# First stage of a fused two-layer kernel rebuilt: order of loads, gate sums and row bounds, halves at its end, constant products in waits

**Profile.** One profiled execution on the slowest core, in us unless ns is written; L12 is line 12 of the kernel. 1 busy time (PEld: TensorE's weight loads), 2 busy tenths in 40 slices (PEclk: granted clock), 3 DMA queues, 4 the chain that ended last, 5 costly groups with the idle time before them and its releaser, 6 DMA issues.

```text
span 679.8 us, 15648 instructions
## 1 busy us (share of the span) xinstructions
PE 591.4 (87%) x4161; PEld 408.4 (60%) x4165; DVE 509.1 (75%) x1364; ACT 441.0 (65%) x739; POOL 372.7 (55%) x586
## 2 busy tenths in 40 slices
PE   4977885877886358999999999999999999999982
PEld 0333333765665235767777777777777777777751
DVE  4746997488878789888888888888776666666650
ACT  1566995698874556887877787777664444444430
POOL 2023662018777784666666665666665555555642
PEclk8977996889977578999999999999999999999997
DMA  7613000236665776989899989896776676556553
GB/s 219 189 41 94 1 0 1 92 103 195 196 203 182 238 228 167 218 174 198 184 199 169 198 156 192 177 137 128 145 141 111 113 112 112 112 112 113 96 91 42
DMA packets 160436, 94.80 MB, mean 139 GB/s; under 512 B 112980, under 2 KB 153572, under 8 KB 160356
## 3 DMA queue, kind: packets, MB, share of 16 engines
q1 hardware_dynamic: 146660, 75.28, 47.6%
q0 software_dynamic: 13696, 18.51, 16.0%
HBM read 44.20 MB, written 23.61 MB: 100 GB/s over the span
## 4 chain that ended last, share of the span: by engine, by line
PE 59%; DVE 15%; issue 6%; DMA 6%; POOL 5%; ACT 4%; SPq 2%; POOLq 1%; DVEq 0%; ACTq 0%
PE ps L676 30%; PE ps L687 16%; POOL rows L1497 3%; DMA out<-small 3%; DMA small<-small 3%; PE ps L570 2%; DVE big L1378 2%; PE ps L655 2%; PE ps L600 2%; PE ps L611 1%; PE ps L622 1%; DVE small L1018 1%; PE ps L728 1%; DVE big L1192 1%; PE ps L552 1%
## 5 line engine op out<-in xcount | busy, mean ns | idle before, releaser
L676 PE MATMUL ps<-big,small 128*128 x1608 | 251.8, 313 | 2.7 <-ACT big L877 1.4
L676 PEld LDWEIGHTS ps<-big,small 128*128 128x128 f16 x1608 | 156.9, 98 | 81.3 <-issue 5.0
L1535 POOL DMA_INDIRECT out<-small x67 | 110.0, 1642 | 145.7 <-DVE small L1315 132.5
L687 PE MATMUL ps<-big,small 128*128 x1139 | 137.1, 274 | 6.0 <-DVE small L1315 4.2
L687 PEld LDWEIGHTS ps<-big,small 128*128 128x128 f16 x1139 | 108.9, 98 | 19.9 <-issue 7.2
L883 ACT ACTIVATE small<-small 128x704 f16<-128x704 f32 x67 | 52.6, 785 | 80.9 <-DVE small L1290 78.9
L1306 DVE SCALAR_TENSOR_TENSOR small<-small 128x64 f16<-128x64 f32 (+1 forms) x134 | 72.4, 581 | 20.7 <-ACT small L887 20.7
L1290 DVE SCALAR_TENSOR_TENSOR small<-ps,small 128x704 f32<-128x704 f32 x67 | 63.5, 947 | 24.2 <-PE ps L676 23.5
L887 ACT ACTIVATE small<-small 128x704 f16<-128x704 f32 x67 | 59.1, 882 | 28.1 <-DVE small L1300 28.1
L1497 POOL DMA_INDIRECT rows<-small x64 | 66.2, 1034 | 18.0 <-issue 16.4
L1508 POOL TENSOR_SCALAR small<-small 128x1 f32<-128x1 f32 x67 | 73.5, 1097 | 0.0
(11 more groups left out here) (242 smaller groups left out, 1027.0 us busy)
## 6 DMA issues: line engine op xcount, KB each, us to landing
small<-rows SPq DMA_DIRECT2D x67, 130.0 KB, 2.7
big<-in_Wg SPq DMA_DIRECT2D x8, 704.0 KB, 5.3
big<-in_Wu SPq DMA_DIRECT2D x8, 704.0 KB, 6.1
big<-in_Wd SPq DMA_DIRECT2D x8, 640.0 KB, 4.8
big<-in_xT SPq DMA_DIRECT2D x8, 512.0 KB, 4.0
small<-in_xT SPq DMA_DIRECT2D x16, 256.0 KB, 4.1
out<-big SPq DMA_DIRECT2D x16, 256.0 KB, 2.7
rows<-small SPq DMA_DIRECT2D x10, 130.0 KB, 2.6
```

Source lines behind the costliest of these rows:

```text
L676: m = e.matmul(ps[:, 2 * j + h, 0:352], xsT_(t)[:, 2 * xp + k, :], bigh[:, bass.ds(o + (4 * j + 2 * wp + k) * I + 352 * h, 352)], start=(n ...
L687: m = e.matmul(ps[:, 7, 0:H], hTE_(t)[:, hc_, :], bigh[:, bass.ds(o + 8 * I + (6 * wp + c) * H, H)], start=(n == 0), stop=(n == len(terms) ...
L1535: e.indirect_dma_start(out=out[:, :], out_offset=bass.IndirectOffsetOnAxis(ap=tok_(t), axis=0), in_=yw_(t), in_offset=None, compute_op=ALU ...
```

**Old kernel.**

| what | us |
|---|---|
| median of 3 runs | 680.04 (678.82 to 687.95) |
| the profiled execution, its time | 681.44 |
| the profiled execution, its span | 679.8 |
| TensorE matmul busy | 591.4 (87%) |
| VectorE busy | 509.1 (75%) |
| ScalarE busy | 441.0 (65%) |
| GpSimd busy | 372.7 (55%) |

**Task.**

```python
c  = (x @ A[id].T) @ B[id].T + emb[id]
xq = clip(round(c / s), -128, 127) * s           # s = sigmoid(clip_x) * max|c| / 127, over all tokens
h  = quant(silu(xq @ quant(w_gate).T) * (xq @ quant(w_up).T))    # again one scale over all tokens
x1 = x + h @ quant(w_down).T
a  = x1 + relu(x1 @ W1[id2] + b1[id2]) @ W2[id2] + b2[id2]
n  = layernorm(a) * gamma[id2] + beta[id2]
cw = top-2 of softmax(n @ Wr), normalised
out = x1 + sum over e of cw[e] * (silu(n @ Wg[e]) * (n @ Wu[e])) @ Wd[e]
```

**Patch.** The loads of x for the first two batches go ahead of the gate weight's; the small loads move to ScalarE's queue. Each expansion follows its own projection. The sums over the router's weights (`column_sums`, `adapter_logits`), and the bound on the rows (`rows_bound`, `rows_scale`), which stood behind the stage or behind the product, are formed inside it; the bodies of the last two are unchanged. The last batch's maximum and the first batch's quantisation go in halves. `keep_busy` issues products of a constant matrix, whose results nobody reads, at seven places. The second down projection moves ahead of the first logits. The token numbers, one iota on GpSimd per step, become one addition on VectorE per batch.

```diff
             e.dma_start(ids[0:1, 0:8], id0).then_inc(S["ids"], 16)
             e.dma_start(ids[0:1, 8:16], id1).then_inc(S["ids"], 16)
-            load_x(0)
-            load_lora(0)
-            load_w(S["wg"], stg, wg)
-            load_x(1)
-            load_lora(1)
-            load_w(S["wu"], stu, wu)
-            for b in (2, 3):
+            for b in range(2):
                 load_x(b)
                 load_lora(b)
-            e.dma_start(WrS, Wr).then_inc(S["wr"], 16)
+            load_w(S["wg"], stg, wg)
+            for b in range(2, 4):
+                load_x(b)
+                load_lora(b)
+            load_w(S["wu"], stu, wu)
-            for k in range(2):
-                e.dma_start(cl[:, k:k + 1], clips[k].partition_broadcast(P)).then_inc(S["clip"], 16)
-            for r, v in enumerate((gam, bet)):
-                e.dma_start(gb[0:80, r, :], v.rearrange("a (u n) -> (a u) n", n=32)).then_inc(S["gb"], 16)
...
+            def keep_busy(n, bank):
+                for _ in range(n):
+                    e.matmul(ps[:, bank, :], onesb, onesb.rearrange("p (a n) -> p a n", a=1).to_broadcast([P, 4, P]), start=True, stop=True)
...
             def rank(b):
                 oh = OH[:, b % 2, :]
-                w.wait_ge("oh", b + 1)
                 w.wait_ge("pos", b)
                 w.wait_ge("xb", XB_UN)
+                if b < last:
+                    keep_busy(3, 6)
+                w.wait_ge("oh", b + 1)
...
             def logits_and_rows(s):
                 b = s // 2
-                w.wait_ge("x1T", s + 1)
                 w.wait_ge("sq", s - 1)
                 w.wait_ge("rg", RG_ALL)
                 w.wait_ge("const", POOL_TG)
                 w.wait_ge("xb", XB_UN)
+                keep_busy(4 if s else 6, 2 + 2 * (s % 2))
+                w.wait_ge("x1T", s + 1)
...
+            def column_sums():
+                w.wait_ge("rg", RG_GT)
+                w.wait_ge("const", POOL_PAD)
+                w.wait_ge("wev", 2)
+                for to, bank in ((GT, 6), (BW, 7)):
...
+            def adapter_logits():
+                w.wait_ge("rg", RG_ALL)
...
+            w.wait_ge("const", POOL_ONES)
+            keep_busy(14, 7)
             project(0)
+            expand(0)
             project(1)
-            turn(0)
-            expand(0)
-            for i in range(2, NB + 1):
-                if i < NB:
-                    project(i)
-                expand(i - 1)
-                if i == 2:
+            expand(1)
+            for i in range(2, NB):
+                project(i)
+                expand(i)
+                if i == 3:
+                    turn(0)
+                if i == 4:
                     turn(1)
+                    column_sums()
                 if i == 6:
-                    turn(2)
+                    adapter_logits()
+            w.wait_ge("w2g", 1)
+            w.wait_ge("xb", XB_SPREAD + 1)
+            turn(2)
+            keep_busy(7, 0)
             across(2)
-
+            keep_busy(8, 0)
             w.wait_ge("edge", 2)
-            w.wait_ge("rg", RG_ALL)
-            w.wait_ge("xb", XB_UN)
+            w.wait_ge("cT", 2 * NB)
             for n in range(6 * NB):
                 b, c = divmod(n, 6)
                 s = n % 4
-                w.wait_ge("xq", 2 * b + 2)
                 w.wait_ge("sil", n - 3)
                 for k in range(2):
+                    w.wait_ge("xq", (2 * b + 4 if b else 2 * k + 2))
                     m = e.matmul(ps[:, s, :], wgT[:, k, P * c:P * c + P], xq[:, b % 2, 512 * k:512 * k + 512], start=(k == 0), stop=(k == 1))
...
-            w.wait_ge(*prod_after(6 * NB - 3))
-            for b in range(NB):
-                for k in range(2):
-                    m = e.matmul(ps[0:65, 5, EC * b:EC * b + EC], LTs[:, b, 65 * k:65 * k + 65], gate_cols(k)[:, b, :],
-                                 start=(k == 0), stop=(k == 1))
-            m.then_inc(S["rgp"], 1)
+            w.wait_ge("sil", 6 * NB - 3)
+            keep_busy(16, 0)
+            w.wait_ge(*prod_after(6 * NB - 1))
             across(KX + 2)
+            keep_busy(18, 0)

             for i in range(1, 17):
+                if i == 2:
+                    dense_down(1)
                 if i >= 2:
                     logits_and_rows(i - 2)
                     adapter_in(i - 2)
-                if i <= ST:
+                if i <= ST and i != 2:
                     dense_down(i - 1)
                 if i >= 2:
                     adapter_out(i - 2)
...
                 w.wait_ge(f"in{b}", 64)
                 for k in range(2):
-                    m = e.activation(cT[:, b, 512 * k:512 * k + 512], ps[:, 2 + 2 * (b % 2) + k, :], ACT.Identity, bias=embS[:, b, k:k + 1])
-                m.then_inc(S["cT"], 1)
+                    e.activation(cT[:, b, 512 * k:512 * k + 512], ps[:, 2 + 2 * (b % 2) + k, :], ACT.Identity,
+                                 bias=embS[:, b, k:k + 1]).then_inc(S["cT"], 1)
...
-            evac_t(0)
-            evac_t(1)
-            evac_w(0)
-            evac_c(0)
-            for i in range(2, NB + 1):
-                if i < NB:
-                    evac_t(i)
-                evac_c(i - 1)
-                if i == 2:
-                    evac_w(1)
-                if i == 6:
-                    evac_w(2)
+            for k in range(2):
+                e.dma_start(cl[:, k:k + 1], clips[k].partition_broadcast(P)).then_inc(S["clip"], 16)
+            e.dma_start(WrS, Wr).then_inc(S["wr"], 16)
+            for r, v in enumerate((gam, bet)):
+                e.dma_start(gb[0:80, r, :], v.rearrange("a (u n) -> (a u) n", n=32)).then_inc(S["gb"], 16)
             w.wait_ge("clip", 32)
             e.activation(sig, cl, ACT.Sigmoid).then_inc(S["sig"], 1)
             w.wait_ge("const", POOL_PAD)
             e.activation(first_silu[:, 0:1], pcol, ACT.Silu)
-            quantise_x(0)
+            for b in range(NB):
+                evac_t(b)
+                evac_c(b)
+                if b == 3:
+                    evac_w(0)
+                if b == 4:
+                    evac_w(1)
+                if b == 6:
+                    w.wait_ge("rgp", 2)
+                    e.activation(W2G[0:65, :], ps[0:65, 7, 0:NB * EC], ACT.Copy).then_inc(S["w2g"], 1)
+            evac_w(2)
+            w.wait_ge("sc", KX)
+            w.wait_ge("cT", 2)
+            for k in range(2):
+                h = slice(512 * k, 512 * k + 512)
+                e.activation(cT[:, 0, h], cT[:, 0, h], ACT.Copy, bias=MAGIC, scale=sc[:, 1:2]).then_inc(S["xm"], 1)
...
-            w.wait_ge("rgp", 2)
-            e.activation(W2G[0:65, :], ps[0:65, 5, 0:NB * EC], ACT.Copy).then_inc(S["w2g"], 1)
+            e.activation(first_exp, pcol, ACT.Exp, scale=0.0)
...
-                e.tensor_scalar(st, st, MAGIC + 127.0, MAGIC - 128.0, ALU.min, ALU.max).then_inc(S["wq"], 1)
-                w.wait_ge("wq", w.up("wq"))
                 w.wait_ge("wt", j)
-                e.tensor_scalar(qb, st, MAGIC, None, ALU.subtract).then_inc(S["wq"], 1)
+                e.tensor_scalar(qb, st, MAGIC + 127.0, MAGIC, ALU.min, ALU.subtract).then_inc(S["wq"], 1)
...
             def largest_c(b):
-                w.wait_ge("cT", b + 1)
-                e.tensor_reduce(mx[:, b:b + 1], cT[:, b, :], AX, ALU.max, apply_absolute_value=True).then_inc(S["mx"], 1)
+                if b < last:
+                    w.wait_ge("cT", 2 * b + 2)
+                    e.tensor_reduce(mx[:, b:b + 1], cT[:, b, :], AX, ALU.max, apply_absolute_value=True).then_inc(S["mx"], 1)
+                else:
+                    for k in range(2):
+                        w.wait_ge("cT", 2 * b + k + 1)
+                        e.tensor_reduce(mx[:, b + k:b + k + 1], cT[:, b, 512 * k:512 * k + 512], AX, ALU.max,
+                                        apply_absolute_value=True).then_inc(S["mx"], 1)
...
+            def clip_first_half(k):
+                h = slice(512 * k, 512 * k + 512)
+                w.wait_ge("xm", k + 1)
+                e.tensor_scalar(xq[:, 0, h], cT[:, 0, h], MAGIC + 127.0, MAGIC, ALU.min, ALU.subtract).then_inc(S["xq"], 1)
+                w.wait_ge("xq", 2 * k + 1)
+                e.tensor_scalar(xq[:, 0, h], xq[:, 0, h], -128.0, None, ALU.max).then_inc(S["xq"], 1)
+
+            def gate_weights():
+                w.wait_ge("wr", 16)
+                w.wait_ge("lt", 128)
...
+                e.tensor_scalar(pv[:, :, 259].bitcast(I32), tok4, float(4 * P * b), None, ALU.add)
...
+            largest_c(0)
             quantise_w(0)
+            largest_c(1)
+            largest_c(2)
             quantise_w(1)
-            largest_c(0)
-            for i in range(2, NB + 1):
-                if i == 4:
-                    quantise_w(2)
-                largest_c(i - 1)
-            w.wait_ge("wr", 16)
-            w.wait_ge("lt", 128)
-            for k in range(2):
-                wr_ = WrS[:, k:k + 1, :].to_broadcast([P, NB, E])
-                for to, at_ in ((GT, 130), (BW, 132)):
```

(159 more changed lines are left out.)

**Predicted.** The prediction took TensorE to bound the first stage, then the maximum, scale and gate and row-bound work before the gated product, then GpSimd the adapter stage. Gains of 2, 3 and 4 us summed to 9 us: 671 us, range 662 to 679.

**Effect.** The kernel now needs 1.4% more time.

The changed kernel took 688.68 us in the median of 10 runs (687.0 to 692.56), the kernel before 679.51 us (677.22 to 687.95). The ratio is 1.0135, with a 95% interval of 1.0098 to 1.0173: slower by about 9 us. The profiled execution has a span of 688.4 us, against 679.8 us.

What follows compares the result with a forecast made beforehand.

Steps and rivals of the forecast that it cites:

- The first stage: From the start to the gated product: earlier start and shorter tail, less waits and added gate work, net 2 us gained.
- the waits between them: First stage: TensorE waits for the copy between projection and expansion, about 0.75 us eight times, costing 6 us.
- The head start: First stage: with x loaded first, the first expansion may start at 8 to 9 us, 8 us earlier.
- The gate work in the stage: First stage: column sums, adapter's logits and a wait for an eviction move in, costing some 5 us.
- The tail from the last expansion's end to the gated product: First stage's end: moving gate work and halving the last maximum and first quantisation takes some 5 us from 10 us.
- Between product and adapter: After the gated product: higher clock from constants, second down projection moved ahead, table load off the path; 3 us gained.
- The adapter stage: GpSimd's scatter-to-power gap shrinks without the token iota, 0.2 to 0.3 us per step over 16 steps; 4 us gained.
- The strongest way to slower: Constants in TensorE's in-order queue limit the adapter stage, 0.7 us per step lost, first stage gains nothing: 690 us.
- From the experts on: From the experts to the end: TensorE is full, and what was saved earlier stays saved.

**Why the prediction was wrong.**

The prediction said 671 us, 9 us faster; the kernel took 688.68 us, 9 us slower.

**The first stage: forecast 2 us of gain, measured 15.9 us of loss. This is the step that failed.** The forecast took every product in the stage at the length it had at full clock, and counted only the waits between them. The waits were counted about right: eight of about 0.65 us from a projection's end to its expansion, 5.4 us by the view of waits (forecast 6). What was missed is what they do to the clock. The granted clock fell to 0.57 between 25 and 35 us and to 0.50 between 56 and 65 us, with TensorE busy for 8.65 of 10 and 8.32 of 9 us. On the chain the eight projections took 22.9 us and the eight expansions 19.4 us; at full clock (1.83 and 1.98 us each) they are 30.5 us. The difference, 11.8 us, is the main cause of the outcome; 1.3 us of it stand in the projection behind the stop for the column sums. Experiments bear it out from both sides: with three constant products in each of these waits, the data wait itself unchanged, the kernel took 680.28 us, 8.4 us less (ratio to the kernel before 0.9990 in place of 1.0135), and its gated product started 10.5 us earlier; and with the new order alone in the kernel before, the time rose to 690.96 us in four runs (ratio 1.0109, 1.0006 to 1.0212).

The Trainium skill's page "TensorE: Matmul & The Clock Gate", section "A second HAM failure mode: psum-queue depth-cycling", reports a kernel in which short idles between groups of matmuls make the clock swing between its two levels. This case's trace agrees, with idles of 0.68 us eight times. Filling them with products only 16 columns wide worked as well (679.49 us), so in these waits it is the idling that counts, and not the width of the work.

The other terms of that stage, by the traces:

- The head start was forecast at 8 us and came to 7.0: the first expansion started at 9.99 us in place of 17.00.
- The gate work in the stage was forecast at 5 us and came to 6.9: TensorE stood idle for 1.7 us ahead of the column sums, waiting for ScalarE, and then worked for 1.96, 2.73 and 0.54 us. Part of this is again the half clock: with the waits filled and the sums moved behind the next projection, the sums took 1.09 us and the product started another 3.6 us earlier.
- The tail from the last expansion's end to the gated product was forecast to shrink by 5 us; it went from 10.16 to 7.23 us, 2.9 less. Seven constant products stood in TensorE's queue ahead of the reduction of the maximum across the partitions, at half clock; that is 1.2 us of the missing 2.1.

The timeline of the changed kernel shows the last point (L1028 writes what L577 reduces, L553 is the constants):

```profile
65.58 2.77 PE L553 MATMUL ps<-small 128*128 128x512 bf16 x7
...
66.66 0.29 DVE L1028 TENSOR_SCALAR small<-small 128x128 f32<-128x128 f32 x1
...
68.19 0.38 PE L577 MATMUL ps<-small 128*128 128x128 f32 x2
```

The input was ready at 66.95 us and its product began at 68.19, behind the constants. In the kernel before it began at once, 49.07 to 49.12 us.

**Between product and adapter: forecast 3 us, measured 2.6 us.** From VectorE's last product to the first scatter the time fell from 42.96 to 40.36 us; that part was right. The two first down projections together took 2.78 us, at a granted clock of 1.00, where one had taken 2.73 at 0.50:

```profile
131.43 2.78 PE ps L625 x24
```

That the clock was up fits the purpose of the constants there; no run takes them out alone.

**The adapter stage: forecast 4 us, measured 1.6 us.** The iota went, but on every other step the time it had filled became a wait. The timeline of GpSimd after (idle time before in brackets, L1539 is the power, L1546 the scatter):

```profile
168.32 0.96 POOL L1546 DMA_INDIRECT rows<-small  x1 [0.30 <-issue]
169.92 0.72 POOL L1539 TENSOR_TENSOR small<-small 128x2 f32<-128x2 f32 x1 [0.64 <-DVE small L1130]
...
174.83 0.96 POOL L1546 DMA_INDIRECT rows<-small  x1 [0.30 <-issue]
175.84 0.72 POOL L1539 TENSOR_TENSOR small<-small 128x2 f32<-128x2 f32 x1
```

At 169.92 us the power waits 0.64 us for VectorE's variance, as long as the gap that was to be saved; at 175.84 us it does not wait. The gap had stood on an iota and on VectorE at once, and the forecast took it for the iota's alone. It also took one wide gap for all 16 steps: in the kernel before, too, the next step's power (163.88 us) followed its iota (163.77, 0.15 long) without a wait.

**The strongest way to slower** was named in the wrong stage: the constant products were to make TensorE the limit of the adapter stage. That stage got shorter. The loss came in the first stage, where the forecast had both facts, the eight waits and a clock that idling or work can change, and did not put them together.

**From the experts on** what was saved or lost before stayed: the first scatter into the output went from 265.29 to 274.61 us, and from it to the end the time is 414.5 us before and 413.8 us after.

**What to carry to other kernels.**

Where TensorE is the limit, a short wait put behind each group of products costs more than its length if the clock falls with it: read the granted clock and the lengths of equal products, not the busy share. The pipelined order of the kernel before, with the next batch's independent product in the wait, kept the clock at 1.00 from 20 to 40 us, and so did three constant products in each wait of the changed kernel, up to a stop of 2 us behind which it was lost. Constants in an in-order queue belong where nothing real can become ready behind them.

**What was not expected of the hardware.**

The same projections and expansions ran back to back at either clock: at 1.00 from 25 to 35 us in the kernel before, with TensorE busy for 10.00 of 10 us, and at 0.50 in the changed kernel with the old order, also busy for 10.00 of 10 us. What differed was an idle stop ahead: the latter had one of 1.38 us shortly before its clock fell. Such a stop does not decide it alone. One of 1.43 us, ahead of the first projection in the kernel with filled waits and later column sums, left the clock at 1.00. In that same kernel the clock fell later on without any stop in the records, from the adapter's logits on (32 products of 10 columns from 41.10 us on; 0.72 from 41 to 44 us with TensorE busy for 3.00 of 3), and the next projection ran at half:

```profile
44.23 1.89 PE L548 MATMUL ps<-big,small 128*16 128x512 f32 x2
```

The Trainium skill's page "TensorE: Matmul & The Clock Gate", section "What's actually happening", describes the lower level as that of an idle engine and the higher as that of a busy one; here TensorE, by its records busy throughout, stayed at the lower level from 17 to 41 us in the changed kernel with the old order, and for 11.00 of 11 us from 45 to 56 us once the load waits of that kernel were filled too; the measurement decides.

When a lost clock comes back stays open. In the changed kernel an expansion was at full speed again (1.98 us at 34.76) right behind a projection that had begun at half, and in the kernel with the old order and filled load waits 25 us of unbroken work were not enough. None of the runs shows what decides it.
